# A dynamic 3x3 convolution on eight cores: low-weight taps into the neighbouring row pair as 64 by 64 products, four tiles for a pair of chunks

## The chip, the cores and the metric

One Trainium2 chip with all 8 cores in use. Each core takes 4 of the 32 images, and the cores exchange nothing. The time of an execution is that of the slowest core, in device microseconds; the figure for a kernel is the median over several executions.

## What is computed

Every image goes through a group norm, a 1x1 projection to 64 channels, a 3x3 convolution whose weights are made from the image itself, a 1x1 projection back to 256 channels, and a residual addition:

```
N, C, H, W = (32, 256, 48, 48)            # Cm = 64, k = 3, all float32
f = relu(einsum('oc,nchw->nohw', Wc, x) + bc)
gk1 = relu(mean(x, axis=(2, 3)) @ Wc.T + bc)
g_kern = gk1[:, :, None] * Wkk + bkk                         # N x 64 x 9
xm = x.reshape(N, C, k, H // k, k, W // k).max(axis=(3, 5))
sk = relu(einsum('oc,nckl->nokl', Wc, xm) + bc)
dynW = relu(einsum('oj,ncjkl->nockl', Wck, stack([g_kern, sk], axis=2)) + bck)
y = conv3x3(f, dynW) + b_ad               # per image, padding 1
out = einsum('oc,nchw->nohw', Wf, y) + bf
# the whole: x + out(group_norm(x)), 32 groups, eps 1e-5
```

## The kernel before

**Layout.** The convolution works on pairs of image rows. Partitions 0 to 63 of `f_hi` hold the 64 channels of the even rows, partitions 64 to 127 those of the odd rows, 24 row pairs of 48 columns. An image is cut into three chunks (`CHUNKS`) of 8 row pairs, so a product has 384 columns. Its output is in one bank of the accumulator, even output rows on partitions 0 to 63, odd ones on 64 to 127. `conv_bank(n, c)` gives two banks to the chunks in turn, and a third to chunk (0, 2). A chunk is written (image, chunk), as (0, 2).

**Precision.** Float32 values are split in two float16 parts: `f_hi` and `f_lo`, and the dynamic weights `dyn_hi` and `dyn_lo`. A chunk is the sum of these products:

- `conv_first(n, c, kind)`: the taps whose input row lies in the output's own row pair, three columns `kx` each of high by high (kind 0), low weights by high f (kind 1), high weights by low f (kind 2). One product is 128 by 128: both input rows, both output rows. For image 0 kinds 0 and 1 are issued singly by `conv_tap(c, kind, kx)`, since its weights come column by column.
- `conv_second(n, c)`: the taps into the row pair above and below. An even output row needs the odd row of the pair before, an odd one the even row of the pair after: 64 input channels each. `even_stack` and `odd_stack` (made by SyncE's transfers of `f_hi` and `f_lo`) hold the high part on one half of the partitions and the low part on the other, so one product 128 rows deep and 64 columns wide takes both. Two of them, one for each half of the output, make a slot; there are three for `dyn_hi` and three for `dyn_lo`. The last adds to `conv_mm`, on which VectorE or ScalarE copies the chunk to Y (`y_out`, `L785` on VectorE, `L542` on ScalarE).
- `unit(n, c, t)`: the output projection of one half of the 256 channels, float32, two products 64 deep and 128 wide, one from each half of Y's partitions into a bank of its own. VectorE adds bias and residual out of them (`unit` on VectorE, `L796`, two instructions for each unit). The units go to two pairs of banks in turn (`IN_F_PAIR` lists those of the first), and `take` makes a unit wait until the one before it in its banks is added.

**Before the convolution** ScalarE and VectorE make the statistics (`group_means`, `group_squares`), `project` makes f from X with float32 products 128 deep and 64 wide (`L991`), and `project_both` gives ScalarE and VectorE what the weights need. `keep_warm` are products of zeros at the start.

**Order.** Nothing is scheduled: each engine runs the list of calls at the end of its block, written by hand, with semaphores between them. On TensorE a chunk's `conv_first` parts are mixed with those of its pair and with units of earlier images.

Of the kernel before, what the change touches and what calls it, by code (L numbers as in the profile page):

```python
# [50 lines left out]
K = 3  # L51
# [65 lines left out]
def build(nc, x, consts, out):  # L117
    N = x.shape[0]
    ctx = ExitStack()
    with ctx:  # L120
# [122 lines left out]
        SUMS_ON_DVE = [3]  # L243
        LOW_ON_POOL = []

        def rows_of(n, t, c):
# [636 lines left out]
        def _(pe):  # L883
# [101 lines left out]
            def project(n, c):  # L985
# [8 lines left out]
                mm.then_inc(f_mm, 1)  # L994

            def conv_first(n, c, kind):

# [7 lines left out]
                if kind == 2:  # L1005
                    pe.wait_ge(f_lo_ready[n], 1)
                    pe.wait_ge(dyn_hi_ready[n], K if n == 0 else 1)
                r = 1 + CROWS * c
                for kx in range(K):
                    nc.tensor.matmul(ps[:, conv_bank(n, c), 0:CPIX],  # L1010
                                     w[:, n, kx, 0:2, :].rearrange("p s o -> p (s o)"),
                                     f[:, n, r:r + CROWS, kx:kx + SIDE],
                                     start=(kind == 0 and kx == 0), stop=False)

            def conv_tap(c, kind, kx):

                if kind == 0:
                    pe.wait_ge(f_hi_ready, CHUNKS - c)
                    if kx == 0:
                        take(conv_bank(0, c), (y_ready[0][c], 1))  # L1020
                pe.wait_ge((dyn_hi_ready, dyn_lo_ready)[kind][0], kx + 1)
                r = 1 + CROWS * c
                nc.tensor.matmul(ps[:, conv_bank(0, c), 0:CPIX],  # L1023
                                 (dyn_hi, dyn_lo)[kind][:, 0, kx, 0:2, :].rearrange("p s o -> p (s o)"),
                                 f_hi[:, 0, r:r + CROWS, kx:kx + SIDE],
                                 start=(kind == 0 and kx == 0), stop=False)

            def conv_second(n, c):


                pe.wait_ge(stacked[n], 4 * 16)
                for w in (dyn_hi, dyn_lo):
                    for kx in range(K):
                        for rows, f, r, slot in ((slice(0, CM), even_stack, 2, 3), (slice(CM, P), odd_stack, 0, 2)):
                            mm = nc.tensor.matmul(ps[rows, conv_bank(n, c), 0:CPIX], w[:, n, kx, slot, :],  # L1035
                                                  f[:, n, r + CROWS * c:r + CROWS * (c + 1), kx:kx + SIDE],
                                                  start=False, stop=(w is dyn_lo and kx == K - 1))
                mm.then_inc(conv_mm[n][c], 1)

            def unit(n, c, t):  # L1040
# [8 lines left out]
                for q in range(PAR):  # L1049
                    lanes = slice(CM * q, CM * (q + 1))  # L1050
                    nc.tensor.matmul(ps[:, bank + q, 0:CPIX], wft[lanes, t, :],  # L1051
                                     Y[lanes, n, CPIX * c:CPIX * (c + 1)], start=True, stop=True).then_inc(out_mm, 1)
# [42 lines left out]
            project(1, 0)  # L1095
            group_means(2)
            conv_second(0, 2)
            conv_second(0, 1)
# [22 lines left out]
            group_squares(3)  # L1121
            unit(1, 0, 1)
            conv_second(1, 2)
            conv_second(2, 2)
# [90 lines left out]
```

## Time and profile before

| | |
|---|---|
| three runs | 108.91, 110.56, 110.65 us, median 110.56 us |
| the profiled execution | 109.01 us |
| spans of its cores | 102.7 to 107.2 us; the slowest, core 3, is shown |
| around the span of core 3 | 1.8 us |
| TensorE (PE) busy | 93.3 us of 107.2, 650 products |
| VectorE (DVE) busy | 83.2 us |
| ScalarE (ACT) busy | 47.4 us |
| GpSimd (POOL) busy | 23.6 us |

The busy shares are means over stages with different limits, so they don't tell what a change in one stage is worth. For that one follows the chain of work that ended last and looks at who is waited for at each place. A product's recorded length contains its way through the array, so products overlap in the timeline: the time that one costs is the distance from its start to the next one's. TensorE's clock has two levels, 1.2 and 2.4 GHz; a stretch's granted clock is the share of the higher one.

### The profile page before, as it was taken

Reading aid. Unit: us, or ns where it says so; the run is one execution under the profiler, and the core shown is the slowest. Engines: PE = TensorE matmul, PEld = TensorE weight load, DVE = VectorE, ACT = ScalarE, POOL = GpSimd, SP = SyncE. Lnnn points to the kernel's source line nnn. Section 1 sums busy time; section 2 is a strip of 40 time slices with the busy share of each in tenths; the row PEclk is TensorE's granted clock in tenths of the full one; section 3 lists DMA queues with packets and bytes.
Section 4 is the critical chain, followed back from the end, with each engine's and each line's share of the span. In section 5 each row is a group of like instructions: output and inputs, shape, how many; then the busy total and the mean of one; then the engine's idle time right before and its main releaser. Section 6 shows DMA issues by size and latency. Waiting matters only on the chain.

```text
span 107.2 us, 1791 instructions; the slowest of 8 cores (102.7 to 107.2 us)
## 1 busy us (share of the span) xinstructions
PE 93.3 (87%) x650; PEld 46.6 (43%) x650; DVE 83.2 (78%) x158; ACT 47.4 (44%) x72; POOL 23.6 (22%) x27
## 2 busy tenths in 40 slices
PE   0599999799899999999958999999959999999730
PEld 0344545333643546644613555355514545444400
DVE  0489994899589968997999916979999866745680
ACT  5008910895799789899976003028010001001100
POOL 8207950000450039902630000001700000000000
PEclk9999999999957999999996699999999999999995
DMA  4999999994409994557050502667007976976446
GB/s 105 251 279 301 335 309 323 337 364 185 121 14 240 337 296 139 130 128 280 15 129 6 129 0 92 256 246 285 8 0 284 251 288 227 377 304 255 188 194 246
DMA packets 6328, 22.13 MB, mean 206 GB/s; under 512 B 688, under 2 KB 944, under 8 KB 5424
## 3 DMA queue, kind: packets, MB, share of 16 engines
q1 hardware_dynamic: 6320, 22.02, 62.6%
q8 instruction: 5, 0.08, 0.3%
q14 instruction: 3, 0.02, 0.1%
HBM read 9.81 MB, written 9.44 MB: 180 GB/s over the span
## 4 chain that ended last, share of the span: by engine, by line
PE 71%; ACT 12%; issue 5%; DVE 5%; DMA 3%; DVEq 1%; ACTq 0%
PE ps L1051 15%; PE ps L1010 14%; PE ps L991 13%; PE ps L899 12%; PE ps L1035 8%; ACT unused L454 4%; PE ps L1023 4%; DVE X L796 3%; DMA const<-consts 3%; ACT unused L463 2%; ACT f L525 2%; PE ps L945 2%; PE ps L948 1%; PE ps L960 1%; ACT f_hi L516 1%
## 5 line engine op out<-in xcount | busy, mean ns | idle before, releaser
L796 DVE SCALAR_TENSOR_TENSOR X<-ps,out_bias,X 128x384 f32<-128x384 f32 x48 | 26.6, 609 | 9.6 <-PE ps L1051 9.6
L1051 PE MATMUL ps<-Y,const 64*128 64x384 f32 x96 | 20.0, 519 | 4.1 <-issue 1.3
L991 PE MATMUL ps<-X,wcn_t 128*64 128x384 f32 x96 | 18.3, 517 | 0.0
L454 ACT ACTIVATE unused<-X 128x2304 bf16<-128x2304 f32 x6 | 12.7, 2118 | 6.4 <-DMA X<-x 6.3
L542 ACT ACTIVATE Y<-ps 128x384 f32<-128x384 f32 x7 | 3.4, 489 | 26.7 <-PE ps L1035 26.7
L899 PE MATMUL ps<-f_hi 128*32 128x448 f16 x62 | 14.9, 396 | 0.0
L676 DVE TENSOR_REDUCE feats<-X 128x6 f32<-128x1536 f32 x8 | 13.8, 1734 | 0.0
L1051 PEld LDWEIGHTS ps<-Y,const 64*128 64x128 f32 x96 | 8.3, 185 | 11.8 <-issue 9.9
L463 ACT ACTIVATE unused<-X,shift 128x2304 bf16<-128x2304 f32 x6 | 13.3, 2210 | 0.1
L414 POOL TENSOR_TENSOR f_lo<-f,f_hi 128x1152 f16<-128x1152 f32 x3 | 6.8, 2267 | 20.0 <-ACT f L525 20.0
L991 PEld LDWEIGHTS ps<-X,wcn_t 128*64 128x64 f32 x96 | 7.0, 144 | 8.6 <-issue 6.9
L899 PEld LDWEIGHTS ps<-f_hi 128*32 128x32 f16 x62 | 6.1, 106 | 8.1 <-issue 4.4
L1035 PE MATMUL ps<-even_stack,dyn_hi 128*64 128x384 f16 x36 | 8.1, 333 | 0.0
L1035 PE MATMUL ps<-odd_stack,dyn_hi 128*64 128x384 f16 x36 | 8.1, 333 | 0.0
L1035 PE MATMUL ps<-odd_stack,dyn_lo 128*64 128x384 f16 x36 | 7.9, 328 | 0.0
L1035 PE MATMUL ps<-even_stack,dyn_lo 128*64 128x384 f16 x36 | 7.9, 328 | 0.0
L1010 PE MATMUL ps<-f_lo,dyn_hi 128*128 128x384 f16 x36 | 7.6, 346 | 0.0
L682 DVE TENSOR_REDUCE feats<-X 128x3 f32<-128x768 f32 x8 | 7.5, 944 | 0.0
L405 POOL TENSOR_TENSOR dyn_b<-const,pooled 128x768 f32<-128x768 f32 x2 | 3.8, 1905 | 12.9 <-DVE pooled L724 12.9
L1010 PE MATMUL ps<-f_hi,dyn_hi 128*128 128x384 f16 x27 | 6.3, 372 | 0.0
L731 DVE SCALAR_TENSOR_TENSOR dyn_a<-per_gain,gain,beside 128x768 f32<-128x768 f32 x4 | 5.4, 1352 | 1.1 <-ACT gain L500 1.0
L659 DVE BATCH_NORM_STATS2 strips<-X 128x6 f32<-128x384 f32 x12 | 5.8, 545 | 0.0
(95 smaller groups left out, 119.7 us busy)
## 6 DMA issues: line engine op xcount, KB each, us to landing
X<-x SPq DMA_DIRECT2D x7, 1152.0 KB, 12.7
out<-X SPq DMA_DIRECT2D x9, 768.0 KB, 3.9
out<-X SPq DMA_DIRECT2D x6, 384.0 KB, 2.4
X<-x SPq DMA_DIRECT2D x3, 384.0 KB, 9.4
even_stack<-f_hi SPq DMA_DIRECT2D x4, 169.0 KB, 2.7
odd_stack<-f_hi SPq DMA_DIRECT2D x4, 169.0 KB, 2.8
even_stack<-f_lo SPq DMA_DIRECT2D x4, 169.0 KB, 2.6
odd_stack<-f_lo SPq DMA_DIRECT2D x4, 169.0 KB, 2.9
```

The source lines that it names most:

```text
L414: nc.gpsimd.tensor_tensor(f_lo[inner], f32[:, n % 2], f_hi[inner], ALU.subtract) \
L454: nc.scalar.activation(unused[:], X[:, n, t, :], ACT.Identity, scale=1.0 / PIX, accum_out=feats[:, n, t, MEAN:MEAN + 1]).then_inc(act_mean, 1)
L463: nc.scalar.activation(unused[:], X[:, n, t, :], ACT.Square, scale=1.0 / SIDE, bias=shift[:, n, t:t + 1], accum_out=feats[:, n, t, VAR:VAR ...
L659: nc.vector.bn_stats(strips[:, n, k, :], X[:, n, 1, STRIP * k:STRIP * (k + 1)]) \
L676: nc.vector.tensor_reduce(found[:, 0:K:K - 1], blocks[:, 0:K:K - 1], AX.XY, ALU.max).then_inc(maxima[n], 1)
L682: nc.vector.tensor_reduce(found[:, 1], blocks[:, 1], AX.XY, ALU.max).then_inc(maxima[n], 1)
L796: ins = nc.vector.scalar_tensor_tensor(out=rows, in0=ps[:, bank + q, 0:CPIX].rearrange("p (r w) -> p r w", w=SIDE), scalar=out_bias[:, t:t ...
L899: nc.tensor.matmul(ps[0:CM // 2, 1, 0:BANK - CM], zeros, f_hi[:, LAST, 0:1, 0:CM // 2].to_broadcast([P, (BANK - CM) // (CM // 2), CM // 2] ...
L991: mm = nc.tensor.matmul(ps[CM * h:CM * (h + 1), F_BANK + c, 0:CPIX], wcn_t[:, n, t, :], rows_of(n, t, c)[:, h], start=(t == 0), stop=(t == ...
L1010: nc.tensor.matmul(ps[:, conv_bank(n, c), 0:CPIX], w[:, n, kx, 0:2, :].rearrange("p s o -> p (s o)"), f[:, n, r:r + CROWS, kx:kx + SIDE], ...
L1035: mm = nc.tensor.matmul(ps[rows, conv_bank(n, c), 0:CPIX], w[:, n, kx, slot, :], f[:, n, r + CROWS * c:r + CROWS * (c + 1), kx:kx + SIDE], ...
L1051: nc.tensor.matmul(ps[:, bank + q, 0:CPIX], wft[lanes, t, :], Y[lanes, n, CPIX * c:CPIX * (c + 1)], start=True, stop=True).then_inc(out_mm, 1)
```

## The change

A table `PAIRS` names ten of the twelve chunks in five pairs; (0, 0) and (1, 0) are in none. The second chunk of a pair is "swapped": its even output rows go to partitions 64 to 127 and the odd ones to 0 to 63 (`out_lanes`). In `conv_second` a paired chunk keeps its three slots of `dyn_hi` and loses those of `dyn_lo`. In their place `conv_low(pair)` multiplies `dyn_lo` by `f_hi` alone, read straight from its 64 partitions: for each column `kx` four products 64 deep and 64 wide, two for each chunk. As the second chunk is swapped, the four lie in four different quarters of the array. Low weights by low f is no longer computed for these taps of paired chunks. `conv_low` stands ahead of the pair's `conv_second` calls.

A swapped chunk can't be made by one 128 by 128 product any more, so `both_rows` issues two of 64 columns for it in `conv_first` and `conv_tap`; `unit` reads its Y from the other half first.

```
+        PAIRS = [((0, 2), (0, 1)), ((1, 2), (2, 2)), ((1, 1), (2, 1)), ((2, 0), (3, 2)), ((3, 1), (3, 0))]
+        PAIRED = [chunk for pair in PAIRS for chunk in pair]
+        SWAPPED = [second for _, second in PAIRS]
+
+        def out_lanes(n, c, half):
+
+            half ^= (n, c) in SWAPPED
+            return slice(CM * half, CM * (half + 1))
...
+            def both_rows(n, c, kx, w, f, start):
+
+                r = 1 + CROWS * c
+                moving = f[:, n, r:r + CROWS, kx:kx + SIDE]
+                if (n, c) in SWAPPED:
+                    for half in range(PAR):
+                        nc.tensor.matmul(ps[out_lanes(n, c, half), conv_bank(n, c), 0:CPIX], w[:, n, kx, half, :],
+                                         moving, start=start, stop=False)
+                else:
+                    nc.tensor.matmul(ps[:, conv_bank(n, c), 0:CPIX],
+                                     w[:, n, kx, 0:2, :].rearrange("p s o -> p (s o)"), moving, start=start, stop=False)
...
             def conv_second(n, c):
 
 
                 pe.wait_ge(stacked[n], 4 * 16)
-                for w in (dyn_hi, dyn_lo):
+                weights = (dyn_hi,) if (n, c) in PAIRED else (dyn_hi, dyn_lo)
+                for w in weights:
                     for kx in range(K):
-                        for rows, f, r, slot in ((slice(0, CM), even_stack, 2, 3), (slice(CM, P), odd_stack, 0, 2)):
-                            mm = nc.tensor.matmul(ps[rows, conv_bank(n, c), 0:CPIX], w[:, n, kx, slot, :],
+                        for half, f, r, slot in ((0, even_stack, 2, 3), (1, odd_stack, 0, 2)):
+                            mm = nc.tensor.matmul(ps[out_lanes(n, c, half), conv_bank(n, c), 0:CPIX], w[:, n, kx, slot, :],
                                                   f[:, n, r + CROWS * c:r + CROWS * (c + 1), kx:kx + SIDE],
-                                                  start=False, stop=(w is dyn_lo and kx == K - 1))
+                                                  start=False, stop=(w is weights[-1] and kx == K - 1))
                 mm.then_inc(conv_mm[n][c], 1)
+
+            def conv_low(pair):
+
+
+                for n, c in pair:
+                    pe.wait_ge(dyn_lo_ready[n], K if n == 0 else 1)
+                for kx in range(K):
+                    for n, c in pair:
+                        for half, r, slot in ((0, 2, 3), (1, 0, 2)):
+                            rows = slice(CM * half, CM * (half + 1))
+                            nc.tensor.matmul(ps[out_lanes(n, c, half), conv_bank(n, c), 0:CPIX],
+                                             dyn_lo[rows, n, kx, slot, :],
+                                             f_hi[rows, n, r + CROWS * c:r + CROWS * (c + 1), kx:kx + SIDE],
+                                             start=False, stop=False)
...
                 for q in range(PAR):
-                    lanes = slice(CM * q, CM * (q + 1))
+                    lanes = out_lanes(n, c, q)
...
+            conv_low(PAIRS[0])
             conv_second(0, 2)
             conv_second(0, 1)
```

The next listings give TensorE's program in order. A row is a line of the kernel, what it writes and reads, and the output's partitions by columns; `x6` are six such in a row. In the old kernel `L1010` is `conv_first`, `L1023` `conv_tap`, `L1035` `conv_second`, `L1051` `unit`, `L991` `project`, `L960` `project_both`, `L945` and `L948` `group_squares`. In the new one `L1014` is `both_rows` as one product 128 wide and `L1011` as two 64 wide, `L1063` is `conv_low`, `L1049` `conv_second`, `L1079` `unit`, `L1000` `project`, `L969` `project_both`, `L954` and `L957` `group_squares`.

TensorE in the taps of image 0, after `group_squares(1)`. Before:

```order
L1023 MATMUL ps<-f_hi,dyn_hi 128x384
L1023 MATMUL ps<-f_hi,dyn_lo 128x384
L1023 MATMUL ps<-f_hi,dyn_hi 128x384
L1023 MATMUL ps<-f_hi,dyn_lo 128x384 x2
L1023 MATMUL ps<-f_hi,dyn_hi 128x384 x2
L991 MATMUL ps<-X,wcn_t 64x384 x8
L1010 MATMUL ps<-f_lo,dyn_hi 128x384 x9
L1023 MATMUL ps<-f_hi,dyn_hi 128x384
```

Now:

```order
L1014 MATMUL ps<-f_hi,dyn_hi 128x384
L1014 MATMUL ps<-f_hi,dyn_lo 128x384
L1011 MATMUL ps<-f_hi,dyn_hi 64x384 x2
L1014 MATMUL ps<-f_hi,dyn_lo 128x384
L1011 MATMUL ps<-f_hi,dyn_lo 64x384 x2
L1014 MATMUL ps<-f_hi,dyn_hi 128x384 x2
L1000 MATMUL ps<-X,wcn_t 64x384 x8
L1011 MATMUL ps<-f_lo,dyn_hi 64x384 x6
L1014 MATMUL ps<-f_lo,dyn_hi 128x384 x6
L1014 MATMUL ps<-f_hi,dyn_hi 128x384
```

Every product of chunk (0, 1) has become two of 64 partitions. Two such pairs stand between wide taps, and `conv_first(0, 1, 2)` is now the narrow head of what was a row of nine wide products.

TensorE from the `conv_first` calls of (1, 2) and (2, 2) to their `conv_second`. Before:

```order
L1010 MATMUL ps<-f_hi,dyn_hi 128x384 x6
L1010 MATMUL ps<-f_lo,dyn_hi 128x384 x6
L1010 MATMUL ps<-f_hi,dyn_lo 128x384 x6
L945 MATMUL ps<-feats,const 64x1 x2
L948 MATMUL ps<-spread,const 64x1 x2
L945 MATMUL ps<-feats,const 64x1 x2
L948 MATMUL ps<-spread,const 64x1 x2
L1051 MATMUL ps<-Y,const 128x384 x2
L1035 MATMUL ps<-even_stack,dyn_hi 64x384
```

Now:

```order
L1014 MATMUL ps<-f_hi,dyn_hi 128x384 x3
L1011 MATMUL ps<-f_hi,dyn_hi 64x384 x6
L1014 MATMUL ps<-f_lo,dyn_hi 128x384 x3
L1011 MATMUL ps<-f_lo,dyn_hi 64x384 x6
L1014 MATMUL ps<-f_hi,dyn_lo 128x384 x3
L1011 MATMUL ps<-f_hi,dyn_lo 64x384 x6
L954 MATMUL ps<-feats,const 64x1 x2
L957 MATMUL ps<-spread,const 64x1 x2
L954 MATMUL ps<-feats,const 64x1 x2
L957 MATMUL ps<-spread,const 64x1 x2
L1079 MATMUL ps<-Y,const 128x384 x2
L1063 MATMUL ps<-f_hi,dyn_lo 64x384 x12
```

The pair's two chunks take turns in `conv_first`, so a row of six wide products has become three wide ones and six narrow ones, three times. The twelve products of `conv_low` stand behind the unit.

TensorE from the unit pair (2, 2, 0), (2, 1, 1) to the `conv_second` of pair 3. Before:

```order
L1051 MATMUL ps<-Y,const 128x384 x4
L1010 MATMUL ps<-f_lo,dyn_hi 128x384 x6
L1010 MATMUL ps<-f_hi,dyn_lo 128x384 x3
L1051 MATMUL ps<-Y,const 128x384 x4
L1035 MATMUL ps<-even_stack,dyn_hi 64x384
```

Now:

```order
L1079 MATMUL ps<-Y,const 128x384 x4
L1011 MATMUL ps<-f_lo,dyn_hi 64x384 x6
L1014 MATMUL ps<-f_lo,dyn_hi 128x384 x3
L1011 MATMUL ps<-f_hi,dyn_lo 64x384 x6
L1079 MATMUL ps<-Y,const 128x384 x4
L1063 MATMUL ps<-f_hi,dyn_lo 64x384 x12
L1049 MATMUL ps<-even_stack,dyn_hi 64x384
```

The products of (3, 2) are narrow now, and the `conv_low` of the pair follows the second pair of units.

## Rows read from the trace of the kernel before

**Rows 1.** The busy time of each engine, from the page (core 3).

```profile
PE 93.3 (87%) x650; PEld 46.6 (43%) x650; DVE 83.2 (78%) x158; ACT 47.4 (44%) x72; POOL 23.6 (22%) x27
```

**Rows 2.** The chain of waits, 50 to 107 us: start, length, engine and line.

```profile
52.98 1.12 ACT f L525
...
56.60 1.12 PE ps L1051 x4
...
71.47 0.24 PE ps L960 x8
...
77.79 2.19 DVE X L796 x4
...
80.45 0.20 issue
...
90.92 0.92 PE ps L1051 x4
```

**Rows 3.** Timeline of TensorE: start, length, line, operands, tile rows*columns, shape, count.

```profile
40.64 0.33 PE L1035 MATMUL ps<-even_stack,dyn_hi 128*64 128x384 f16 x1
...
40.64 0.33 PE L1035 MATMUL ps<-odd_stack,dyn_hi 128*64 128x384 f16 x1
...
42.12 0.33 PE L1035 MATMUL ps<-even_stack,dyn_lo 128*64 128x384 f16 x1
...
42.38 0.92 PE L1051 MATMUL ps<-Y,const 64*128 64x384 f32 x4
...
52.87 0.35 PE L1035 MATMUL ps<-even_stack,dyn_hi 128*64 128x384 f16 x1
...
53.05 0.33 PE L1035 MATMUL ps<-even_stack,dyn_hi 128*64 128x384 f16 x1
...
96.70 0.33 PE L1035 MATMUL ps<-odd_stack,dyn_lo 128*64 128x384 f16 x1
...
96.95 0.67 PE L1010 MATMUL ps<-f_hi,dyn_lo 128*128 128x384 f16 x3
```

**Rows 4.** The same timeline around 38 us and from 81 to 84 us.

```profile
38.25 0.33 PE L1023 MATMUL ps<-f_hi,dyn_hi 128*128 128x384 f16 x1
...
38.51 1.51 PE L991 MATMUL ps<-X,wcn_t 128*64 128x384 f32 x8
...
81.50 1.16 PE L1010 MATMUL ps<-f_hi,dyn_hi 128*128 128x384 f16 x6
...
82.50 0.66 PE L1010 MATMUL ps<-f_hi,dyn_lo 128*128 128x384 f16 x3
...
83.27 1.56 PE L1051 MATMUL ps<-Y,const 64*128 64x384 f32 x8
```

**Rows 5.** Stretch: busy (count) of PE, PEld, DVE, ACT, POOL, granted clock, DMA.

```profile
28.00:32.00 4.00, 3.57 (x29) 1.93 (x30) 2.44 (x9) 3.25 (x9) 2.74 (x2) 0.73 0.35 87
...
56.00:60.00 4.00, 3.40 (x12) 1.49 (x13) 4.00 (x6) 2.05 (x2) 0.00 (x0) 0.65 0.11 25
```

**Rows 6.** Timeline of TensorE on core 5, at full clock.

```profile
30.62 1.19 PE L991 MATMUL ps<-X,wcn_t 128*64 128x384 f32 x6 [0.44 <-DVE wcn_t L710]
```

**Rows 7.** Timeline of VectorE on core 3.

```profile
41.50 0.56 DVE L785 COPY Y<-ps 128x384 f32<-128x384 f32 x1 [0.45 <-PE ps L1035]
...
80.83 2.18 DVE L796 SCALAR_TENSOR_TENSOR X<-ps,out_bias,X 128x384 f32<-128x384 f32 x4
...
89.53 1.13 DVE L796 SCALAR_TENSOR_TENSOR X<-ps,out_bias,X 128x384 f32<-128x384 f32 x2
...
98.81 2.19 DVE L796 SCALAR_TENSOR_TENSOR X<-ps,out_bias,X 128x384 f32<-128x384 f32 x4 [1.25 <-PE ps L1051]
```

**Rows 8.** Timeline of TensorE, waits of three late units (idle before, releaser).

```profile
79.19 0.92 PE L1051 MATMUL ps<-Y,const 64*128 64x384 f32 x4 [0.82 <-DVE X L796]
...
97.82 1.56 PE L1051 MATMUL ps<-Y,const 64*128 64x384 f32 x8 [0.19 <-DVE X L796]
...
101.26 1.56 PE L1051 MATMUL ps<-Y,const 64*128 64x384 f32 x8 [0.78 <-ACT Y L542]
```

More of the change, by code:

```diff
@@ L1007, in conv_first @@
                     pe.wait_ge(dyn_hi_ready[n], K if n == 0 else 1)
-                r = 1 + CROWS * c
                 for kx in range(K):
[L1010 to L1013, printed above, removed]
+                    both_rows(n, c, kx, w, f, kind == 0 and kx == 0)
             def conv_tap(c, kind, kx):
@@ L1021, in conv_tap @@
                 pe.wait_ge((dyn_hi_ready, dyn_lo_ready)[kind][0], kx + 1)
[L1022 to L1026, printed above, removed]
+                both_rows(0, c, kx, (dyn_hi, dyn_lo)[kind], f_hi, kind == 0 and kx == 0)
             def conv_second(n, c):
                 pe.wait_ge(stacked[n], 4 * 16)
-                for w in (dyn_hi, dyn_lo):
+                weights = (dyn_hi,) if (n, c) in PAIRED else (dyn_hi, dyn_lo)
+                for w in weights:
                     for kx in range(K):
-                        for rows, f, r, slot in ((slice(0, CM), even_stack, 2, 3), (slice(CM, P), odd_stack, 0, 2)):
-                            mm = nc.tensor.matmul(ps[rows, conv_bank(n, c), 0:CPIX], w[:, n, kx, slot, :],
+                        for half, f, r, slot in ((0, even_stack, 2, 3), (1, odd_stack, 0, 2)):
+                            mm = nc.tensor.matmul(ps[out_lanes(n, c, half), conv_bank(n, c), 0:CPIX], w[:, n, kx, slot, :],
                                                   f[:, n, r + CROWS * c:r + CROWS * (c + 1), kx:kx + SIDE],
-                                                  start=False, stop=(w is dyn_lo and kx == K - 1))
+                                                  start=False, stop=(w is weights[-1] and kx == K - 1))
                 mm.then_inc(conv_mm[n][c], 1)
+            def conv_low(pair):
[9 more added lines that the diff above has]
+                                             start=False, stop=False)
             def unit(n, c, t):
@@ L1122, in _ @@
             unit(1, 0, 1)
+            conv_low(PAIRS[1])
             conv_second(1, 2)
@@ L1138, in _ @@
             unit(1, 2, 0)
+            conv_low(PAIRS[2])
             conv_second(1, 1)
@@ L1152, in _ @@
             unit(2, 1, 0)
+            conv_low(PAIRS[3])
             conv_second(2, 0)
@@ L1163, in _ @@
             unit(3, 2, 1)
+            conv_low(PAIRS[4])
             conv_second(3, 1)
```

## Prediction

> **What bounds the kernel now.** I read the busy shares first. TensorE is busy for 87% of the span and VectorE for 78% [rows 1]: both are near the limit, so a saving on TensorE is worth something only where VectorE doesn't end the same wait. The chain of waits says where that is [rows 2]. TensorE sets the time through the taps of image 0 up to `group_squares(2)` near 44 us. Then ScalarE's statistics of image 3 carry the chain to its `L525` at 52.98, and VectorE's copy of Y decides when `unit(1,0,0)` can start at 56.60. TensorE carries it again up to 71.47 (`project_both(3)`). After that VectorE holds it: its four evictions from 77.79 on release TensorE. From 83.27 the two engines alternate.
>
> **Slots and switches.** I count TensorE in slots. In `conv_second` two 64-column halves start together (40.64), and from there to 42.12 are nine slots: 0.164 us each [rows 3]. A 128 by 128 product costs the same: six of them from 81.50 to 82.50 [rows 4]. So splitting a 128 by 128 product into two 128 by 64 halves costs no stream time, and dropping three slots saves 3 x 0.164 = 0.49 us.
>
> What isn't free is a change of the array's shape. From the last 128 by 64 start (96.70) to the first 128 by 128 one (96.95) it is 0.25 us instead of 0.164 [rows 3]; from 128 by 128 (38.25) to 128 by 64 (38.51) it is 0.26 [rows 4]. So leaving a shape costs 0.09 to 0.10 us, and the first gap after entering 128 by 64 is 0.18 (52.87 to 53.05), another 0.02 [rows 3]. I take 0.105 us for each switch between 128 by 128 and 128 by 64. A detour through 64 by 64, which no row prices for products of this length, I put at 0.12, one switch with its slow first gap; its bounds are nothing and two switches, 0.21.
>
> The rows show that every such border pays. The Trainium skill (TensorEngine Tiling (Array Packing), Key Properties) has the rule for it, that a change of tiling mode drains TensorE; the trace agrees, with 0.09 to 0.10 us. The skill's page TensorE: Matmul & The Clock Gate (Single matmul latency) gives (398 + N)/2.4 ns for one product, 326 ns for 384 columns; an estimate that waits out such a whole latency at each switch charges 0.16 us for one, and the sum below would be about +2.4 us. The measured 0.25 and 0.26 us speak against that.
>
> **What changes on TensorE alone.** Ten paired chunks lose three slots each, and five `conv_low` calls add three each if their four tiles run together: 15 slots less, 2.45 us. Against it stand switches: the second chunk of each pair has its `conv_first` products in 128 by 64 halves, between chunks that stay 128 by 128. Counted in the new order against the old: 6 more from 28.6 to 40.3; 6 more from 57.6 to 63.8 (five in `conv_first`, one detour by `conv_low`); 5 more from 71.5 to 76.2; 2 from 80.6 to 83.3; 3 from 83.3 to 87.8; 3 from 90.9 to 94.4; none after. These are 25, about 2.7 us. TensorE's work stays the same in sum, and what decides is which of the two lies on the path.
>
> **Place by place.**
> - *Taps of image 0, 28.6 to 40.3.* TensorE has no idle time here on the core shown, the slowest: 6 x 0.105 = +0.63. It was granted 0.73 of full clock from 28 to 32 us, part of it at 1.2 GHz [rows 5]. On a core at full clock TensorE waits 0.44 us for VectorE before `project(1,2)` [rows 6], which hides the four switches ahead of it, and the term is only +0.2. The slowest core sets the time, so I take +0.63.
> - *Pair 0, 40.3 to 42.4.* Nine slots instead of twelve. But `unit(0,2,0)` needs Y of chunk (0,2), and that chunk still ends after six slots (three low, three high), when VectorE copies it: from 41.50, 0.56 us [rows 7]. With the 0.20 us between such a copy and the unit [rows 2] the unit can start at 42.27, against 42.38 now [rows 3]. So -0.11 of the 0.49; the rest becomes a wait of TensorE, and `group_squares(2)`, for which ScalarE waits, is queued behind it.
> - *Pair 1, 56.6 to 71.5.* TensorE alone is on the path, and what follows (the projection of image 3) takes all of it: -0.49, with 5 x 0.105 + 0.12 = +0.65. Net +0.16.
> - *Pair 2, 71.5 to 80.6.* TensorE waits 0.82 us for an eviction before `unit(2,2,1)` [rows 8], and this covers +0.65 - 0.49. Nothing is saved, nothing lost. The cover is VectorE's weight sums of image 3, ahead of the evictions at 77.79; without it this place costs +0.16.
> - *80.6 to 83.3.* The last 128 by 128 product starts at 82.83 (82.50 and two slots), and the unit could follow at 83.09. It starts at 83.27, when VectorE has released its bank: 80.83 + 2.18, and 0.26 for the handover [rows 4, 7]. Two switches are 0.21 against a cover of 0.18: +0.03.
> - *Pair 3, 83.3 to 90.9.* Two switches and the detour before `conv_second(2,0)` ends: +0.33. The saving doesn't count: (2,0) is still complete after six slots, VectorE copies it, evicts `unit(2,1,0)` from 89.53 to 90.66 [rows 7], and only then may `unit(2,0,1)` take the bank, at 90.92 [rows 2].
> - *90.9 to 94.4.* Three switches, TensorE alone on the path: +0.32.
> - *Pair 4 and the tail.* From here on a pair of units takes 3.44 us, of which VectorE's four evictions are 2.19 (98.81 [rows 7]). `conv_second(3,0)` ends 0.49 us earlier, but the bank of `unit(3,0,0)` is released at 98.81 + 2.19 + 0.26 = 101.26, and that is when it starts already [rows 8]. At most -0.03.
>
> Sum: 0.63 - 0.11 + 0.16 + 0 + 0.03 + 0.33 + 0.32 - 0.03 = **+1.3 us**. The profiled execution took 109.01 us, span 107.2 and 1.8 around it, and would become 110.3. The median of the three runs is 110.56, 1.55 above it; the terms don't depend on which run it is, and I forecast 110.56 + 1.3 = **111.9 us**, 1.2% more.
>
> ScalarE, GpSimd and the transfers get no new work; in the swapped chunks only the halves of Y change lanes. `conv_low` waits for the low weights alone, which VectorE has made well before each place, and for no stacked copy.
>
> **Rivals.**
> - *Switches between 128 by 128 and 128 by 64 cost nothing here.* For: of the two borders, the one at 38.51 also goes from f16 to f32. Against: the one at 96.95 is f16 to f16 and pays as well [rows 3]. Then of the sum remain two detours on the path (0.24), -0.11, -0.49 and -0.03: -0.4, or 110.2, and 109.9 if the detours are free too. This is the rival on the other side, faster than before; it decides when a switch costs less than 0.03 us.
> - *The four tiles don't run at once.* The trace shows two column halves together [rows 3] and two row halves together (a pair of units, eight passes in 1.56 us, as many as the projection's in 1.51 [rows 4]), never four. If `conv_low` takes six slots, pairs 0, 1 and 3 lose another 0.49 each and pair 4 0.49 less its wait of 0.19 [rows 8]: +1.8 on top, 113.7, which is 2.8% more. By the Trainium skill (TensorE: Matmul & The Clock Gate, Measured speedup vs the span model) tiles of both kinds run together, each starting some 4 ns behind the other; no row here shows it for four.
> - *The clock.* The core shown had a second stretch at the lower level, 0.65 of full clock from 56 to 60 us, after TensorE had run one unit in 2.3 us [rows 2, 5]. That is 0.35 x 4 = 1.4 us lost. The new waits could bring one more such stretch to the slowest core: 1.3 + 1.4 = 2.7, 113.3.
>
> **Chances.** Forecast 0.55; free switches 0.20; four tiles in two rounds 0.13; one more stretch at the lower clock 0.12. The cases reach from 109.9 to 113.7; the forecast's own range, with the bounds of the detour and with the cover of 0.44 on a core at full clock, is 111.2 to 112.2. The three runs lie 1.7 us apart, so I add 0.4 below: 109.5 to 113.7. A measurement of this kernel can tell about 2% from no change, 2.2 us. Forecast and free switches stay inside that but for their edges: faster 0.06, within 0.67, slower 0.27.
>
> **What the changed profile would show.** A gap near 0.26 us at each border of 128 by 128 and 128 by 64 in `conv_first`; at 0.17 the first rival holds. The twelve `conv_low` products of a pair within 0.5 us, four with one start; near 1 us, the second holds. A new wait of `unit(0,2,0)` for VectorE's copy of Y, 0.2 to 0.4 us. The pairs of evictions at the end still 3.44 us apart. I would be wrong most of all if stretches at the lower clock come or go, since one is worth as much as the whole sum.

## The result and the profile after

The changed kernel took a median of 111.4 us over four executions (110.25 to 113.54), the kernel before 109.73 over four (108.91 to 110.65). The ratio is 1.0186 with an interval of 1.0104 to 1.0268: slower, by 1.1 to 2.9 us; whether it is more than 2% stays open. Ratios compare only executions in which neither die of the chip ran longer at a lower clock than the other; of e2 below one such execution is left, so it has none. The slowest core of the profiled execution is core 2, with a span of 108.5 us. TensorE is busy for less time than in [rows 1], with 45 products more:

```profile
PE 92.1 (85%) x695; PEld 42.9 (40%) x695; DVE 84.5 (78%) x158; ACT 47.4 (44%) x72; POOL 22.8 (21%) x27
```

The timeline of TensorE on core 2, to hold against [rows 3, 4]; `L1014` are wide `conv_first` products, `L1011` the two halves of a swapped chunk, `L1063` is `conv_low`, `L1049` `conv_second`:

```profile
59.00 0.67 PE L1014 MATMUL ps<-f_hi,dyn_hi 128*128 128x384 f16 x3
...
59.59 0.69 PE L1011 MATMUL ps<-f_hi,dyn_hi 128*64 128x384 f16 x6
...
60.21 0.67 PE L1014 MATMUL ps<-f_lo,dyn_hi 128*128 128x384 f16 x3
...
60.81 0.69 PE L1011 MATMUL ps<-f_lo,dyn_hi 128*64 128x384 f16 x6
...
64.30 0.69 PE L1063 MATMUL ps<-f_hi,dyn_lo 64*64 64x384 f16 x12
...
64.92 0.35 PE L1049 MATMUL ps<-even_stack,dyn_hi 128*64 128x384 f16 x1
```

Three wide products take 0.59 to 0.60 us until the next shape starts (59.00 to 59.59), and the six halves of three products 0.62 (59.59 to 60.21), where three slots are 0.49: each border costs 0.10 to 0.13 us, in both directions. The twelve products of `conv_low` take 0.62 us with their border. In the trace the four of one column start at 64.302, 64.306, 64.309 and 64.312 us and the next four at 64.490, so all four quarters of the array run at once. By the Trainium skill (TensorE: Matmul & The Clock Gate, Measured speedup vs the span model) such tiles start about 4 ns apart, and the trace agrees with 3 to 4 ns.

In pair 0 the four don't start together. TensorE on core 3, with `L942` the small products of `group_means(2)`:

```profile
38.57 0.29 PE L942 MATMUL ps<-feats,const 64*64 64x1 f32 x4
38.66 0.35 PE L1063 MATMUL ps<-f_hi,dyn_lo 64*64 64x384 f16 x2
38.70 0.26 PE L942 MATMUL ps<-feats,const 64*64 64x1 f32 x4
38.82 0.67 PE L1063 MATMUL ps<-f_hi,dyn_lo 64*64 64x384 f16 x10
39.42 0.35 PE L1049 MATMUL ps<-even_stack,dyn_hi 128*64 128x384 f16 x1
```

The first two tiles start between those small products, the other two 0.16 us later, on all eight cores. From 38.57 to the start of `conv_second` it is 0.85 us; it was 0.33 before.

The late units on the same timeline, which answer to [rows 8]:

```profile
79.33 0.92 PE L1079 MATMUL ps<-Y,const 64*128 64x384 f32 x4 [0.72 <-DVE X L805]
...
90.39 0.92 PE L1079 MATMUL ps<-Y,const 64*128 64x384 f32 x4 [0.32 <-issue]
...
91.48 0.92 PE L1079 MATMUL ps<-Y,const 64*128 64x384 f32 x4 [0.17 <-issue]
...
98.80 1.56 PE L1079 MATMUL ps<-Y,const 64*128 64x384 f32 x8 [0.25 <-ACT Y L551]
...
102.23 1.56 PE L1079 MATMUL ps<-Y,const 64*128 64x384 f32 x8 [1.26 <-DVE X L805]
```

The wait before `unit(2,2,1)` is 0.72 instead of 0.82. In pair 3, TensorE stands before both its units now (0.32 and 0.17): the three slots saved have become waits. The last pair of units has a wait of 1.26 for its bank where it had 0.78 for Y: what `conv_second(3,0)` saves is waited away. VectorE shows why, as in [rows 7]:

```profile
89.62 0.56 DVE L794 COPY Y<-ps 128x384 f32<-128x384 f32 x1 [0.68 <-PE ps L1049]
...
90.10 1.13 DVE L805 SCALAR_TENSOR_TENSOR X<-ps,out_bias,X 128x384 f32<-128x384 f32 x2
```

```profile
96.28 2.19 DVE L805 SCALAR_TENSOR_TENSOR X<-ps,out_bias,X 128x384 f32<-128x384 f32 x4 [2.66 <-PE ps L1079]
...
99.79 2.19 DVE L805 SCALAR_TENSOR_TENSOR X<-ps,out_bias,X 128x384 f32<-128x384 f32 x4 [1.31 <-PE ps L1079]
...
103.22 2.19 DVE L805 SCALAR_TENSOR_TENSOR X<-ps,out_bias,X 128x384 f32<-128x384 f32 x4 [1.25 <-PE ps L1079]
```

Y of (2,0) is copied at 89.62 and `unit(2,1,0)` evicted until 91.23, after which `unit(2,0,1)` starts at 91.48. The evictions at the end are 3.51 and 3.43 us apart. In the first of these pairs the unit at 98.80 waits for ScalarE's Y of (3,1). On core 3 of before it waited for its bank, and that Y was ready only a little sooner:

```profile
97.06 0.49 ACT L542 ACTIVATE Y<-ps 128x384 f32<-128x384 f32 x1 [6.52 <-PE ps L1035]
```

**By stages.** The table gives the time from one mark on TensorE to the next, read from the starts in the trace of each core. The marks are the first product on `spread` in `group_squares(1)`, then the first products of `unit(0,2,0)`, of the same line in `group_squares(2)`, of `unit(1,0,0)`, `project_both(3)`, `unit(2,2,0)`, `unit(2,0,1)`, `unit(3,2,0)`, `unit(3,0,0)`; the 1.10 us from `unit(0,2,0)` to `group_squares(2)` and the 3.18 from `unit(3,0,0)` to the end of VectorE's last eviction are the same in all kernels and left out. "Full clock" is a stage without a stretch at 1.2 GHz. Where all cores at full clock agree to 0.03 us, one value stands; where they fall into two groups, both, with the number of cores of eight in each (cores with a stretch at the lower clock in the stage are left out of the value).

| stage, us | before | after | forecast of the difference | measured |
|---|---|---|---|---|
| taps of image 0, to `unit(0,2,0)` | 12.47 or 13.60 | 12.70 or 13.62 | +0.52, at full clock +0.1 | +0.23 or +0.02 |
| the same, with a stretch at the lower clock and the late copy of Y (core 2 of both) | 14.51 | 14.95 | +0.52 | +0.44 |
| to `unit(1,0,0)`, from `group_squares(2)` | 11.78 (5) or 13.12 (3) | 11.78 (4) or 13.12 (4) | 0 | 0 |
| to `project_both(3)` | 13.09 | 13.29 | +0.16 | +0.20 |
| to `unit(2,2,0)` | 11.97 | 12.02 | +0.03 | +0.05 |
| to `unit(2,0,1)` | 7.66 | 8.02 | +0.33 | +0.36 |
| to `unit(3,2,0)` | 3.43 | 3.78 | +0.32 | +0.35 |
| to `unit(3,0,0)` | 6.91 | 6.97 (7.13 on core 4) | -0.03 | +0.06 |

The stages behind `unit(1,0,0)` add up to +1.02. With the taps it is 1.0 us on a core at full clock whose Y is late anyway, 1.25 on one where VectorE is in time, and 1.5 on one with a stretch at the lower clock. Behind VectorE's last eviction the last transfer of the output goes out (on core 2 issued at 105.44, landed at 108.06): 2.75 to 2.97 us to the end of the span before, 2.81 to 3.26 after. That is about 0.2 more, which no term of the forecast has; its cause is open.

The profiled executions, slowest core against slowest core, differ by 1.2 us (107.2 and 108.5), close to the forecast, but not by its terms. Core 3 of before had two stretches at the lower clock while TensorE worked, and the one from 57 us on makes its stage to `project_both(3)` 14.70 us. Core 2 of after had only the first: -1.41 there. It has the late copy of Y instead: 14.95 us in the first stage against 13.58, +1.37. The other stages add 0.82, the start and the end 0.46.

**What I hadn't seen.** The first and the third stage come in two lengths, 1.1 and 1.3 us apart. Core 2 has the long first one. VectorE, then GpSimd, then TensorE on it:

```profile
39.88 2.35 DVE L740 SCALAR_TENSOR_TENSOR dyn_a<-per_gain,gain,beside 128x768 f32<-128x768 f32 x1
...
43.12 0.56 DVE L794 COPY Y<-ps 128x384 f32<-128x384 f32 x1
```

```profile
39.92 1.49 POOL L414 TENSOR_TENSOR dyn_b<-const,pooled 128x768 f32<-128x768 f32 x1 [8.71 <-DVE pooled L733]
...
42.37 1.81 POOL L417 TENSOR_TENSOR dyn_a<-dyn_a,dyn_b 128x768 f32<-128x768 f32 x1 [0.96 <-DVE dyn_a L740]
```

```profile
43.93 0.92 PE L1079 MATMUL ps<-Y,const 64*128 64x384 f32 x4 [1.23 <-DVE Y L794]
```

Core 3 of the same execution, in the same order:

```profile
37.82 1.02 DVE L740 SCALAR_TENSOR_TENSOR dyn_a<-per_gain,gain,beside 128x768 f32<-128x768 f32 x1
...
40.15 0.56 DVE L794 COPY Y<-ps 128x384 f32<-128x384 f32 x1 [0.45 <-PE ps L1049]
```

```profile
37.87 2.32 POOL L414 TENSOR_TENSOR dyn_b<-const,pooled 128x768 f32<-128x768 f32 x1 [7.39 <-DVE pooled L733]
```

```profile
40.96 0.92 PE L1079 MATMUL ps<-Y,const 64*128 64x384 f32 x4 [0.36 <-DVE Y L794]
```

VectorE's `gain_part(1)` and GpSimd's first product of the weight sums start within 0.05 us of each other: VectorE's pooled features release GpSimd's, and `gain_part(1)` is VectorE's next call. Either VectorE's takes 1.02 us and GpSimd's 2.32, or VectorE's 2.35 and GpSimd's 1.49. The loser's time is that of both, 2.51 us, less 0.16 to 0.19: one of them waits until the other is nearly or quite done. When VectorE is the loser it is 1.3 us late; Y of (0,2), which otherwise waits 0.45 us for TensorE, is copied 0.9 us later, and `unit(0,2,0)` waits 1.23 us instead of 0.36. In the profile of before this happened on three cores of eight, though not on the core of [rows 3, 7]. Core 2 of before:

```profile
39.52 2.35 DVE L731 SCALAR_TENSOR_TENSOR dyn_a<-per_gain,gain,beside 128x768 f32<-128x768 f32 x1
```

```profile
43.58 0.92 PE L1051 MATMUL ps<-Y,const 64*128 64x384 f32 x4 [0.78 <-DVE Y L785]
```

In the profile of after it was seven of eight. The same contest follows for image 2 (three cores before, four after) and makes the two lengths of the third stage. The Trainium skill (SBUF — State Buffer, Who interferes with whom) says that a VectorE instruction with two inputs in SBUF contends with a GpSimd instruction that reads SBUF, as its second input comes through a read interface that the two share, and that whoever issues first has the shared ports for the whole instruction while the other is blocked. The trace agrees in both outcomes, but for the 0.16 to 0.19 us: 1.02 us for a VectorE that is first, 2.35 behind GpSimd's 1.49. By the recorded starts VectorE is 0.04 or 0.05 us ahead in both, so the profile's times don't tell who will win.

### The profile page after: what moved, and what is told of

Same layout as the page of the kernel before. It is cut to its first block, busy times and chain, and to the rows that moved or that the text cites. A ratio compares the mean times of both kernels' runs of the same rounds, so it can differ in the third digit from the quotient of the medians.

```text
span 108.5 us, 1886 instructions; the slowest of 8 cores (104.1 to 108.5 us)
## 1 busy us (share of the span) xinstructions
PE 92.1 (85%) x695; PEld 42.9 (40%) x695; DVE 84.5 (78%) x158; ACT 47.4 (44%) x72; POOL 22.8 (21%) x27
## 4 chain that ended last, share of the span: by engine, by line
PE 64%; ACT 12%; DVE 10%; issue 6%; DMA 3%; DVEq 1%; ACTq 0%
PE ps L1079 14%; PE ps L908 11%; PE ps L1000 11%; PE ps L1014 10%; PE ps L1011 8%; DVE X L805 5%; ACT unused L463 4%; DMA const<-consts 3%; PE ps L1049 3%; DVE dyn_a L740 2%; ACT unused L472 2%; ACT f L534 2%; PE ps L1063 2%; PE ps L954 2%; PE ps L957 1%
## 5 line engine op out<-in xcount | busy, mean ns | idle before, releaser
L1079 PE MATMUL ps<-Y,const 64*128 64x384 f32 x96 | 19.8, 514 | 6.1 <-DVE X L805 2.0
L1000 PE MATMUL ps<-X,wcn_t 128*64 128x384 f32 x96 | 17.9, 508 | 0.0
L685 DVE TENSOR_REDUCE feats<-X 128x6 f32<-128x1536 f32 x8 | 13.8, 1735 | 0.5 <-DMA X<-x 0.5
L1079 PEld LDWEIGHTS ps<-Y,const 64*128 64x128 f32 x96 | 8.3, 185 | 13.9 <-issue 11.9
L1000 PEld LDWEIGHTS ps<-X,wcn_t 128*64 128x64 f32 x96 | 6.8, 141 | 8.4 <-issue 7.3
L740 DVE SCALAR_TENSOR_TENSOR dyn_a<-per_gain,gain,beside 128x768 f32<-128x768 f32 x4 | 6.7, 1684 | 1.1 <-ACT gain L509 1.0
L1049 PE MATMUL ps<-even_stack,dyn_hi 128*64 128x384 f16 x36 | 7.4, 333 | 0.0
L1049 PE MATMUL ps<-odd_stack,dyn_hi 128*64 128x384 f16 x36 | 7.4, 333 | 0.0
L414 POOL TENSOR_TENSOR dyn_b<-const,pooled 128x768 f32<-128x768 f32 x2 | 3.0, 1490 | 14.2 <-DVE pooled L733 14.2
L1014 PE MATMUL ps<-f_hi,dyn_hi 128*128 128x384 f16 x21 | 5.5, 349 | 0.0
L1014 PE MATMUL ps<-f_hi,dyn_lo 128*128 128x384 f16 x21 | 5.3, 339 | 0.0
L534 ACT ACTIVATE f<-ps,f_bias 128x1152 f32<-128x1152 f32 x4 | 4.8, 1211 | 0.0
L506 ACT ACTIVATE f_bias<-ps,const 128x1 f32<-128x1 f32 x4 | 1.0, 256 | 8.4 <-PE ps L969 8.4
```

Source lines behind the costliest of these rows:

```text
L685: nc.vector.tensor_reduce(found[:, 0:K:K - 1], blocks[:, 0:K:K - 1], AX.XY, ALU.max).then_inc(maxima[n], 1)
L740: nc.vector.scalar_tensor_tensor(out=dyn_a[:, n], in0=per_gain[:], scalar=gain[:, n:n + 1], in1=beside[:], op0=ALU.mult, op1=ALU.add).then ...
L1000: mm = nc.tensor.matmul(ps[CM * h:CM * (h + 1), F_BANK + c, 0:CPIX], wcn_t[:, n, t, :], rows_of(n, t, c)[:, h], start=(t == 0), stop=(t == ...
L1014: nc.tensor.matmul(ps[:, conv_bank(n, c), 0:CPIX], w[:, n, kx, 0:2, :].rearrange("p s o -> p (s o)"), moving, start=start, stop=False)
L1049: mm = nc.tensor.matmul(ps[out_lanes(n, c, half), conv_bank(n, c), 0:CPIX], w[:, n, kx, slot, :], f[:, n, r + CROWS * c:r + CROWS * (c + 1 ...
```

## The experiments

Nine kernels ran, each timed against the kernel before. Stages are named by the unit that ends them, and their values are of cores at full clock.

**e1_split_only: the split alone.**

```
-        PAIRED = [chunk for pair in PAIRS for chunk in pair]
+        PAIRED = []
...
-            conv_low(PAIRS[0])
...
-            conv_low(PAIRS[4])
```

> The changed kernel without conv_low: all chunks keep their three slots of low weights in conv_second, and the swapped chunks still make their conv_first products in two halves of 64 columns. All of the reference is computed. Theory (switches of the array's shape cost 0.10 to 0.12 us each and lie on the path): 0.63 in the taps of image 0, 0.53 before pair 1, 0.03 at 80.6 us, 0.21 before pair 3, 0.32 after it, so 1.7 us over the kernel before, 1.2 to 1.7. Rival (the loss comes from Y being late, or from VectorE and GpSimd holding each other up around gain_part(1)): no slot is taken away here, so Y is as late as before and the kernel is within 0.4 us of the kernel before.

Measured: 112.0 us, ratio 1.0277 (1.0236 to 1.0319). The stage to `project_both(3)` is 13.66, +0.57 for five more switches; to `unit(2,0,1)` 7.90, +0.24 for two; to `unit(3,2,0)` 3.78, +0.35 for three. That is 0.114 to 0.12 us each. In the taps 13.61, as with the change. The rival falls, and the price per switch stands, a tenth above mine. The stages account for 1.2 us at full clock; the median is 2.9 over that of the kernel before (109.11 in this series), more than the stages and than the 1.2 to 1.7 expected. In this profile VectorE lost the contest for image 2 on five cores of eight, and seven had a stretch at the lower clock in the taps. The slowest, core 0, had a longer one (15.70 us in the first stage), and its last transfer took 3.95 us behind VectorE's last eviction, where no core of before took over 2.97.

**e2_all_narrow: no switches.** Every wide product in two halves.

```
-                if (n, c) in SWAPPED:
+                if True:
                     for half in range(PAR):
```

> The changed kernel with every conv_first and conv_tap product in two halves of 64 columns, in all chunks, so that conv_first, project and conv_second have one shape. Low by low is left out for paired chunks as in the changed kernel. Theory (switches cost, halves cost no stream time): against the kernel before, 0.5 us less in the taps, 0.1 for pair 0, 0.49 - 0.12 for pair 1, +0.12 for pair 3, so 0.8 to 1.0 us less than the kernel before and 2.2 to 2.9 us less than the changed kernel. Rival (two halves cost more than one wide product, by weight loads or issue): 17 to 20 slots on the path with 0.02 or more each, so no faster than the kernel before.

Measured: 111.68 us over eight executions, one of 109.1 and seven from 111.55 to 113.84, and no ratio. The kernel before had 109.11 in this series, so the gain expected in the median didn't come. The stages can be read: to `project_both(3)` 12.74 (-0.35), to `unit(2,2,0)` 11.98, to `unit(2,0,1)` 7.79 (+0.13), to `unit(3,2,0)` 3.44, to `unit(3,0,0)` 6.98. The taps are 12.28 or 13.61. So behind the taps the mechanism holds stage by stage, with the three slots of pair 1 as the only gain there, and my total of 0.8 to 1.0 us was too high: the gain in the taps exists only where VectorE isn't the one waited for, and it is 0.2 us at full clock (12.28 against 12.47) and 0.6 on core 5, with a stretch at the lower clock (13.02 against 13.58).

**e5_narrow_no_low: the halves alone**, the edits of e1 and e2 together.

> Every conv_first and conv_tap product in two halves of 64 columns and no conv_low, with the three slots of low weights back in conv_second; all of the reference is computed. Theory (halves cost nothing, switches do): from unit(1,0,0) on every stage of an undisturbed core is within 0.03 us of the kernel before (13.09, 11.97, 7.66, 3.43, 6.91), and only the taps of image 0 gain, 0.2 us at full clock. conv_low with all halves narrow was 12.74 in the first of these stages, so conv_low itself is then worth 0.49 - 0.14 there. Rival (narrow halves save or cost by themselves): these stages move by more than 0.05 us.

Measured: 110.41 us, ratio 1.0087 (1.0034 to 1.0141). The stages are 13.11, 11.98, 7.67, 3.45 and 6.91 (7.00 on three cores), within 0.02 us of before but for these. TensorE's timeline on its core 6: twelve halves take as long as the six wide products at 81.50 in [rows 4]:

```profile
59.15 1.18 PE L1011 MATMUL ps<-f_hi,dyn_hi 128*64 128x384 f16 x12
...
60.17 1.16 PE L1011 MATMUL ps<-f_lo,dyn_hi 128*64 128x384 f16 x12
...
61.16 1.16 PE L1011 MATMUL ps<-f_hi,dyn_lo 128*64 128x384 f16 x12
```

Between e5 and e2 lies `conv_low` alone: 13.11 to 12.74, -0.37 us for pair 1, and 7.67 to 7.79, +0.12 for pair 3. The ratio of 1.0087 isn't in the stages; on five cores VectorE lost the contest for image 2, and whether the halves bring that about stays open.

**e3_low_unswapped: the exchange of lanes undone**, so that `conv_first` is wide and `conv_low` has two quarters of the array.

```
-        SWAPPED = [second for _, second in PAIRS]
+        SWAPPED = []
```

> The changed kernel without the exchange of lanes: conv_first is wide again in all chunks, and the twelve products of conv_low fall on two quarters of the array only, for both chunks in turn. Theory: conv_low takes six slots, 1.0 us, instead of 0.5; TensorE does the same number of slots as before, but the first chunk of a pair is complete three slots later. Against the kernel before: +0.37 at pair 0 where VectorE is in time, +0.12 at pair 1, +0.6 at pair 3, +0.3 at pair 4, so +1.0 to +1.4 us. Rival (only switches inside conv_first matter): +0.2 us for the detours, within 0.4 us of the kernel before.

Measured: 111.62 us, ratio 1.0149 (1.0081 to 1.0216). TensorE on its core 5 has `conv_low` in 1.10 us instead of 0.62:

```profile
63.28 1.18 PE L1063 MATMUL ps<-f_hi,dyn_lo 64*64 64x384 f16 x12
...
64.38 0.35 PE L1049 MATMUL ps<-even_stack,dyn_hi 128*64 128x384 f16 x1
```

The stages to `project_both(3)`, `unit(2,0,1)` and `unit(3,0,0)` are 13.21, 8.27 and 7.50: +0.12, +0.61, +0.59 against +0.12, +0.6, +0.3 expected. The first is the bare price of the detour. The second and third say what it costs when the first chunk of a pair is complete three slots later: all of it, in the tail too, where I had counted on a cover of 0.19. At pair 0, core 5 alone is at full clock with VectorE in time: 12.93 instead of 12.47, +0.46 against +0.37 expected.

**e7_after_grouped: the same products in another order.** Six lines of TensorE's program exchanged in pair 1, two before `unit(3,2,0)`.

```
             conv_first(1, 2, 0)
-            conv_first(2, 2, 0)
             conv_first(1, 2, 2)
-            conv_first(2, 2, 2)
             conv_first(1, 2, 1)
+            conv_first(2, 2, 0)
+            conv_first(2, 2, 2)
             conv_first(2, 2, 1)
...
             conv_first(3, 0, 0)
-            conv_first(3, 1, 0)
             conv_first(3, 0, 2)
+            conv_first(3, 1, 0)
```

> The changed kernel with conv_first of pair 1 issued chunk by chunk instead of in turn, and (3,0) ahead of (3,1): four switches of the array's shape fewer before project_both(3) and two fewer before unit(3,2,0). Theory: the stage from unit(1,0,0) to project_both(3) falls from 13.29 to 12.84 us and the one from unit(2,0,1) to unit(3,2,0) from 3.78 to 3.55; 0.7 us less in all than the changed kernel. Rival (the cost is that of the narrow products, not of the borders between the two): nothing moves, as the number of narrow and wide products is the same.

Measured: the stages are 12.84 (from 13.29) and 3.55 (from 3.78), both as expected, so the border costs and not the narrow product. TensorE on its core 4, to hold against 59.00 to 60.81 above:

```profile
60.89 0.67 PE L1014 MATMUL ps<-f_hi,dyn_hi 128*128 128x384 f16 x3
...
61.40 0.66 PE L1014 MATMUL ps<-f_lo,dyn_hi 128*128 128x384 f16 x3
...
61.89 0.66 PE L1014 MATMUL ps<-f_hi,dyn_lo 128*128 128x384 f16 x3
...
62.48 0.69 PE L1011 MATMUL ps<-f_hi,dyn_hi 128*64 128x384 f16 x6
...
63.00 0.66 PE L1011 MATMUL ps<-f_lo,dyn_hi 128*64 128x384 f16 x6
```

From wide to wide and from narrow to narrow it is 0.49 to 0.52 us for three slots, and only 61.89 to 62.48 has the border. The median doesn't show it: 112.64 us, ratio 1.0257 (1.0135 to 1.0379). In the profiled execution, cores 2 and 4 had a stretch at the lower clock ahead of `group_squares(1)`, which came 3 us late on them. The 0.7 us of the two stages are below what the median of this kernel tells.

**e4_after_gain_first: one contest removed.** On VectorE:

```
-            pooled_features(1)
             gain_part(1)
+            pooled_features(1)
```

> The changed kernel with one exchange on VectorE: gain_part(1) ahead of pooled_features(1), so that VectorE's product of 768 columns has begun a microsecond before GpSimd can start its own. Theory of the contest (the two engines start within 0.05 us of each other, and VectorE's product takes 1.02 us if it is first and 2.35 us if it isn't; in the changed kernel it was 2.35 on seven cores of eight, before on three): it takes 1.02 us on all cores, unit(0,2,0) waits some 0.3 us instead of 1.2, and the kernel is 0.8 to 1.0 us faster than the changed one, 0.4 to 1.2 us slower than the kernel before. Rival (the later engine ScalarE or GpSimd takes over, because the pooled features are now 1.0 us later): the same time as the changed kernel within 0.3 us.

Measured: 111.04 us, ratio 1.0184 (1.0149 to 1.0219), no different from the change. `gain_part(1)` takes 1.01 or 1.02 us on all eight cores and the first stage is 13.00 instead of 13.62 at full clock (or instead of 12.70 where VectorE was first by itself). For images 0 and 3 both kernels make `gain_part` first already, and it takes 1.02 us on every core. So the cause of the two lengths is shown, but the gain is 0.6 us, not 0.8 to 1.0, and the median doesn't fall: in this profile VectorE lost the second contest, for image 2, on seven cores of eight.

**e6_before_gain_first: both contests removed, in the kernel before.** The same exchange for images 1 and 2.

> The kernel before with gain_part ahead of pooled_features on VectorE for images 1 and 2. Theory of the contest: both products of 768 columns take 1.02 us on all cores; from group_squares(1) to unit(0,2,0) 13.0 us or less at full clock on every core (before 12.47 or 13.60), from group_squares(2) to unit(1,0,0) 11.8 on every core (before 11.78 or 13.12). Cores that lost neither contest lose 0.3 us, those that lost both gain 1.9; the slowest of eight has mostly lost at least one, so the median falls by 0.8 to 1.5 us. Rival (GpSimd's sums, now a microsecond later, are what the chain waits for): the second stage becomes 12.4 us or more and the median stays within 0.4 us.

Measured: 108.72 us, ratio 0.9892 (0.9829 to 0.9956), 0.5 to 1.9 us faster. VectorE, then GpSimd on its core 1:

```profile
41.12 1.01 DVE L731 SCALAR_TENSOR_TENSOR dyn_a<-per_gain,gain,beside 128x768 f32<-128x768 f32 x1
...
42.05 0.60 DVE L724 TENSOR_SCALAR pooled<-ps,f_bias 128x6 f32<-128x6 f32 x3
```

```profile
42.73 1.49 POOL L405 TENSOR_TENSOR dyn_b<-const,pooled 128x768 f32<-128x768 f32 x1 [8.31 <-DVE pooled L724]
...
44.30 1.82 POOL L408 TENSOR_TENSOR dyn_a<-dyn_a,dyn_b 128x768 f32<-128x768 f32 x1
```

VectorE's product is done before GpSimd's begins, and GpSimd no longer waits between its two. The first stage is 13.01 on every core at full clock, the third 11.72 to 11.75 on all eight. The rival (GpSimd a microsecond too late) falls.

**e9_after_both_gain_first: both contests removed, in the changed kernel.**

> The changed kernel with gain_part ahead of pooled_features for images 1 and 2, so that neither contest between VectorE and GpSimd is left to chance. It stands to the same edit of the kernel before as the change stands to the kernel before. Theory (the change itself costs 1.0 us on a core at full clock and 1.4 to 1.5 on one with a stretch at the lower clock in the taps; the rest of the measured 2 us was how the contests fell): stages of an undisturbed core 13.0, 1.10, 11.75, 13.27, 12.02, 8.02, 3.78, 6.97, and a ratio to the kernel before 1.0 to 1.4 points above the 0.989 of the same edit on the kernel before, so 0.999 to 1.003. Rival (the change also brings more contests or more stretches at the lower clock): the ratio is 1.01 or more, with the same stages.

Measured: 109.46 us, ratio 1.0005 (0.9961 to 1.0048). Its stages at full clock are 13.00, 1.10, 11.71, 13.30, 12.02, 8.02, 3.78 and 6.97; those of e6 are 13.01, 1.10, 11.74, 13.07, 11.97, 7.66, 3.43 and 6.91. The difference is 1.0 us, and with a stretch at the lower clock in the taps (14.2 to 14.4 against 13.8) 1.5. The ratios differ by 0.0113, 1.2 us, and by 0.4 to 2.1 if both intervals are taken into account. With the contests gone from both, the cost of the change agrees with its stages, as far as these intervals tell. The two were timed in separate series, each against the kernel before.

**e8_picked: what pays, alone.** `conv_low` for pair 1 only (so low by low is left out for its two chunks), all products of pair 1 and of image 0 narrow, `gain_part` first for images 1 and 2.

```
-        PAIRS = [((0, 2), (0, 1)), ((1, 2), (2, 2)), ((1, 1), (2, 1)), ((2, 0), (3, 2)), ((3, 1), (3, 0))]
+        PAIRS = [((1, 2), (2, 2))]
...
-                if (n, c) in SWAPPED:
+                if n == 0 or (n, c) in PAIRED:
```

> conv_low for pair 1 alone, all conv_first products of that pair and of image 0 in halves, all other chunks as before, and gain_part ahead of pooled_features for images 1 and 2. Low by low is left out for the taps into the neighbouring rows of (1,2) and (2,2). Theory: the stage to project_both(3) is 12.74 us instead of 13.09, the later ones 11.97, 7.66, 3.43 and 6.91 as before, the two ahead of unit(1,0,0) 13.0 or less and 11.8. Against the kernel before 1.1 to 1.8 us faster, 1.0 to 1.7%. Rival (stretches at the lower clock follow from less work on TensorE): more cores with two such stretches, and no faster than the kernel before.

Measured: 108.61 us, ratio 0.9902 (0.9852 to 0.9952). The stages are 13.02, 11.71, 12.74, 11.97, 7.66, 3.43 and 6.90, as expected, so it has 0.33 us less than e6 on TensorE's path. Timed, the two can't be told apart. It is 1.0% faster than the kernel before (0.5 to 1.5), and by the quotient of the two ratios about 2.8% faster than the changed one. Nearly all of the 1.0% is the exchange on VectorE, which alone gave 1.1%.

## Why the prediction was right, and where its steps missed

The forecast was 111.9 us, 1.2% more; measured were 111.4 and 1.9% (1.0 to 2.7). The direction holds, and so does the mechanism, that borders between shapes on TensorE's path cost more than the saved slots give back. That the two times lie so near each other is in part luck: the forecast started from a median of 110.56, which became 109.73 with the fourth execution, and added 1.3 where 1.7 were measured. It is luck too that the profiled execution took 110.25 where 110.3 was forecast: the slowest core is another one, with +1.37 in the taps and -1.41 in the stage to `project_both(3)`, where +0.52 and +0.16 were forecast.

- **Slots.** Right. Halves cost nothing (e5: stages within 0.02 us), and three slots are 0.49.
- **The price of a switch.** 0.105 us forecast, 0.114 to 0.12 measured (e1). The detour through 64 by 64, put at 0.12 with bounds of 0 and 0.21, is 0.12 alone (e3). A whole latency, 0.16, is excluded.
- **Pair 1.** +0.16 forecast, +0.20 measured, of which e5 and e2 show -0.37 for `conv_low` and e1 shows +0.57 for the five switches.
- **Pair 3, the three switches after it.** +0.33 and +0.32 forecast, +0.36 and +0.35 measured. The slots saved became TensorE's waits of 0.32 and 0.17 us, by the chain named: the chunk complete after six slots, VectorE's copy, its eviction, the bank.
- **Taps and pair 0.** The term of +0.63 - 0.11 was mis-sized. Up to `group_means(2)` the switches cost 0.26 us at full clock (10.04 to 10.30) and about 0.5 with a stretch at the lower clock (11.15 on core 3 of before, 11.64 to 11.69 after; other cores of before have 11.09 to 11.74, by where the stretch lies). Pair 0 gives back 0.04, not 0.11, since `conv_low` and its border take 0.52 us in place of three slots. Where VectorE is in time that makes +0.23 at full clock, and +0.46 with one stretch (13.58 to 14.04 on cores 0 and 3 of e7, whose taps are those of the change). Where VectorE is the loser of the contest it is +0.02 at full clock and +0.44 with a stretch. I read the term from core 3, where `gain_part(1)` took 1.02 us. On three other cores of the same execution it took 2.35. There, at full clock, VectorE alone decides when the copy comes, and both the switches and the saving disappear behind it. The wait of `unit(0,2,0)`, forecast at 0.2 to 0.4 us, is 0.36 in the one case and 1.23 in the other.
- **The tail.** -0.03 was wrong in sign: +0.06. The 0.19 us before `unit(3,1,1)` [rows 8] was hardly a cover for a later Y: ScalarE's copy ended at 97.55, with 0.20 us to the unit that is 97.75, and the unit started at 97.82. The cover was 0.07, and the detour costs 0.12. e3 loses 0.59 there, where 0.3 was expected.
- **Rivals.** Free switches: excluded by e7, where the same products in another order give back 0.45 us. Four tiles in two rounds: excluded by the four starts within 0.010 us in pairs 1 to 4; e3 shows the time such a kernel would have. In pair 0, where two tiles start 0.16 us later, `conv_low` with its borders still takes 0.52 us, about three slots and not six. One more stretch at the lower clock: it happens in this kernel and in all its variants, e1 and e5 among them, and I can't show that the change brings more of them. In the series of e9 the mean granted clock over all cores and executions is 0.981 for the changed kernel with the exchange and 0.981 for the kernel before. In e2 two to five cores had a mean clock of 0.952 or less in seven of eight executions, in e5 none in twelve; what sets these stretches off stays open.
- **What remains of the 1.9%.** The stages give 1.0 to 1.5 us, the measured 1.1 to 2.9. e9 against e6, without the contests, gives 1.2 (0.4 to 2.1), and the last output 0.2. The excess in the first measurement fits the contests, seven lost for image 1 against three, but one profile of each kernel can't show that the change makes VectorE lose more often: e7, whose program is the same up to there, lost four.

## What to carry to other kernels

Before packing TensorE's products into smaller tiles, count the borders between shapes that it brings: here each cost 0.12 us, so three slots saved were gone after four, and products of one shape should be issued together. Then ask which result is waited for: a saving behind the last one needed does nothing. And read a term of the sum on several cores of the trace, since an instruction may have two durations.

## What the runs showed of the hardware

- Four 64 by 64 products with 384 columns each, on the four quarters of the array and in two banks, take one slot of 0.164 us or a little more (0.19 and 0.17 between the groups of four) when the array is free; behind eight small 64 by 64 products two of the first four started 0.16 us later (pair 0); on two quarters the same twelve take 1.10 us instead of 0.62.
- A change between 128 by 128 and 128 by 64 costs 0.10 to 0.13 us, in both directions, f16 to f16 as well, and a detour through 64 by 64 0.12. To 64 by 128 (f16 to f32) it is 0.255 us from the last start instead of 0.164, 0.09 more (core 0 of after).
- VectorE's product with two inputs in SBUF takes 1.02 us or, behind a product of GpSimd that reads SBUF too, 2.35. The two start within 0.05 us of each other, and it fell both ways between cores of one execution. Putting VectorE's a microsecond ahead, for two images, made the kernel before 1.1% faster (0.4 to 1.7).
